# Four units of image 0 done among its small stages, ahead of the loop

### What does this kernel compute?

```python
# x: (8, 256, 128, 128) float32; wr: (256, 256); M = 7
xf = jnp.fft.fftshift(jnp.fft.fft2(x, norm='ortho'), axes=(-2, -1))
mag = jnp.abs(xf).mean(axis=1)
center = mag[:, h0:h0 + M, w0:w0 + M].reshape(B, M * M)
hid = jax.nn.relu(center @ w1 + b1)
params = hid @ w2 + b2                      # 3 numbers for each image
kern = _aniso_kernels(params)               # one 7x7 kernel for each image
stacked = jnp.concatenate([xf.real, xf.imag], axis=1)
filt = jax.vmap(conv_one)(stacked, kern)    # 7x7 convolution of the spectrum, zero-padded
real_f, imag_f = (filt[:, :C], filt[:, C:])
rr = jnp.einsum('bchw,oc->bohw', real_f, wr)
ii = jnp.einsum('bchw,oc->bohw', imag_f, wr)
out_f = jnp.fft.ifftshift(jax.lax.complex(rr, ii), axes=(-2, -1))
return jnp.fft.ifft2(out_f, norm='ortho').real + x
```

### What does the change do?

The first four units (eight tiles, instead of four tiles) are mixed in image 0's slots, and they are also projected, spread and weighed there. GpSimd adds their rows to `res` first; gamma is added to these sums afterwards, and the eight stores follow together. A second stretch ahead of the loop runs image 1's slots 0 to 15 with gamma's seven first spreads; the loop starts at unit 4. Only groups 0 to 3 of image 1 are projected by `first_project` in early slots; groups 4 to 7 go by the slots 39, 47, 55 and 59 that the later images use, and their loads stand behind the first mixing and residual loads.

```diff
@@ -33,6 +33,7 @@
 CENTRE_PAIRS = 25
 GLAG = 3
 EARLY = 4
+FIRST = FG + 4
 FRONT_PLACE = [[0, 1, 2, 3, 4, 5, 0, 1], [4, 5, 0, 1, 4, 5, 0, 1]]
@@ -104,9 +105,14 @@
 AT_TOTAL, AT_MAG, AT_CENTRE, AT_RAD, AT_HALF, AT_LAM, AT_EXPO, AT_EXP, AT_NORM, AT_CMAP = 5, 6, 7, 15, 16, 18, 19, 21, 22, 23
-FIRST_RAW = {6: 0, 9: 1, 12: 2, 14: 3, 17: 4, 19: 5, 21: 6, 25: 7}
-FIRST_TURN = {12: 0, 13: 1, 15: 2, 18: 3, 20: 4, 22: 5, 26: 6, 28: 7}
-FIRST_MIX = {33: 0, 40: 1, 50: 2, 58: 3}
+
+FIRST_RAW = {6: 0, 9: 1, 15: 2, 18: 3}
+FIRST_TURN = {12: 0, 13: 1, 17: 2, 20: 3}
+FIRST_MIX = {10: 0, 14: 1, 16: 2, 19: 3, 36: 4, 37: 5, 43: 6, 45: 7}
+FIRST_PROJECT = {30: 0, 33: 1, 41: 2, 47: 3}
+FIRST_SPREAD = {31: 0, 35: 1, 44: 2, 49: 3}
+
+FIRST_GAMMA = [(-3, -2), (-1, 0), (1, 2), (3,)]
 def a_order():
...
@@ -331,7 +337,7 @@
         def front_used(engine, b, g):
-            if b < 2:
+            if b * FG + g < FIRST:
                 engine.wait_ge(pre_mm, b * FG + g + 1)
             else:
                 engine.wait_ge(a_mm, at_a["raw", b, g] + 1)
@@ -375,19 +381,29 @@
                 if g == 5:
                     for dst, src in consts:
                         sp.dma_start(dst[:], src).then_inc(const_in, 16)
-            for g in range(6):
+            for g in range(2):
                 load_front(1, g)
             for t in range(XS):
                 load_mix(t)
-            for g in range(6, FG):
+            for g in range(2, 4):
                 load_front(1, g)
-            for t in range(RS):
+            for t in range(8):
+                load_res(t)
+            for t in range(4, 8):
+                load_mix(t)
+                load_front(1, t)
+            for t in range(8, 12):
+                load_mix(t)
+            for t in range(8, RS):
                 load_res(t)
             for t in range(TOTAL):
                 p, s = t // TILES, 2 * (t % TILES)
-                if RS <= t + 13 < TOTAL:
+                if t == 2 * EARLY:
+                    for k in range(RS, t + 13):
+                        load_res(k)
+                if 2 * EARLY <= t and t + 13 < TOTAL:
                     load_res(t + 13)
-                if t + XS < TOTAL:
+                if 2 * EARLY <= t and t + XS < TOTAL:
                     load_mix(t + XS)
                 if p + 2 < NB:
                     for at in (s, s + 1):
@@ -396,14 +412,27 @@
         @block_ctx.gpsimd
         def _(pool):
-            for t in range(TOTAL):
+            def add(t):
+                v = res[:, t % RS, :, :]
+                nc.gpsimd.tensor_tensor(v, v, zs[:, t % ZS, :, :], ALU.add).then_inc(r_add, 1)
+
+            def store(t):
+                n = ROWS * (t % TILES)
+                pool.dma_start(out[t // TILES, :, n:n + ROWS, :], res[:, t % RS, :, :]).then_inc(stored[t % RS], 16)
+
+            for t in range(2 * EARLY):
+                pool.wait_ge(y_set, 4 * (t + 1))
+                pool.wait_ge(xm_in[t % RS], 16)
+                add(t)
+            pool.wait_ge(gam_add, GI)
+            for t in range(2 * EARLY):
+                store(t)
+            for t in range(2 * EARLY, TOTAL):
                 pool.wait_ge(y_set, 4 * (t + 1))
                 pool.wait_ge(gam_add, GI * (t // 8 + 1))
-                v = res[:, t % RS, :, :]
-                nc.gpsimd.tensor_tensor(v, v, zs[:, t % ZS, :, :], ALU.add).then_inc(r_add, 1)
+                add(t)
                 pool.wait_ge(r_add, t + 1)
-                n = ROWS * (t % TILES)
-                pool.dma_start(out[t // TILES, :, n:n + ROWS, :], v).then_inc(stored[t % RS], 16)
+                store(t)
             for s in range(RS):
                 pool.wait_ge(stored[s], 16 * (TOTAL // RS))
@@ -422,7 +451,8 @@
                 bank_free("raw", b, g)
                 for a in range(2):
                     for j in range(4):
-                        last = mm(ps[32 * j:32 * j + 32, A, :], proj[:, a, :], xn[:, g % 2, :, 2 * j + a, :],
+                        last = mm(ps[32 * j:32 * j + 32, A, :], proj[:, a, :],
+                                  places[front_place(b, g)][:, :, 2 * j + a, :],
                                   start=(a == 0), stop=(a == 1))
                 last.then_inc(a_mm, 1)
...
@@ -457,8 +487,6 @@
                     pe.wait_ge(xc_in[t % XS], 16 * (t // XS + 1))
                 if t >= 1:
                     pe.wait_ge(z_sb, 2 * t - 1 + pair)
-                else:
-                    pe.wait_ge(pre_sb, 2 * FG)
                 for i in range(2):
                     n = 2 * pair + i
                     for h in range(CH):
@@ -475,6 +503,8 @@
                 b, first = divmod(8 * u, H)
                 pe.wait_ge(z_sb, 4 * u + 4)
+                if first == 0:
+                    pe.wait_ge(a_read, at_a["kn", b, 0] + 1)
                 if u >= 1:
                     pe.wait_ge(d_sb, u)
                 for e in range(2):
@@ -486,7 +516,10 @@
             def spread(u):
                 pe.wait_ge(d_sb, u + 1)
-                pe.wait_ge(gam_add, gam_before(u + 1))
+                if u == 0:
+                    pe.wait_ge(pre_beta, FIRST)
+                if u >= EARLY:
+                    pe.wait_ge(gam_add, gam_before(u + 1))
                 if u >= 1:
                     pe.wait_ge(y_set, 8 * u)
                 for e in range(2):
@@ -501,10 +534,7 @@
                 if chunk >= NB * 4:
                     return
                 b, ci = divmod(chunk, 4)
-                if u >= 1:
-                    pe.wait_ge(y_set, 8 * u)
-                if u == -GLAG:
-                    pe.wait_ge(pre_beta, 2 * FG)
+                pe.wait_ge(y_set, 8 * max(u, EARLY))
                 pe.wait_ge(a_read, at_a["gt", b, v] + 1)
                 if gam_before(u) > 0:
                     pe.wait_ge(gam_add, gam_before(u))
@@ -525,14 +555,19 @@
                         first_project(f, FIRST_RAW[s])
                     if s in FIRST_TURN:
                         first_turn(f, FIRST_TURN[s])
+                if f < NB:
+                    if s in AT_RAW and f * FG + AT_RAW[s] >= FIRST:
+                        front_project(f, AT_RAW[s])
+                    if s in AT_TURN and f * FG + AT_TURN[s] >= FIRST:
+                        front_turn(f, AT_TURN[s])
+                if f == 1:
+                    if s in FIRST_SPREAD:
+                        spread(FIRST_SPREAD[s])
                     if s in FIRST_MIX:
                         mix(FIRST_MIX[s], 0)
                         mix(FIRST_MIX[s], 1)
-                elif f < NB:
-                    if s in AT_RAW:
-                        front_project(f, AT_RAW[s])
-                    if s in AT_TURN:
-                        front_turn(f, AT_TURN[s])
+                    if s in FIRST_PROJECT:
+                        project(FIRST_PROJECT[s])
             def chain(q, s):
                 if s == AT_SPEC:
@@ -639,26 +674,30 @@
             pe.wait_ge(const_in, CONST_READY)
             pe.wait_ge(const_set, MEMSETS)
             clear_delta()
-            for u in range(-UNITS, NB * UNITS):
+            for s in range(SLOTS):
+                slot(-1, s)
+            for u in range(EARLY):
+                slot(0, 4 * u)
+                gamma_spread(FIRST_GAMMA[u][0])
+                slot(0, 4 * u + 1)
+                slot(0, 4 * u + 2)
+                for k in FIRST_GAMMA[u][1:]:
+                    gamma_spread(k)
+                slot(0, 4 * u + 3)
+            for u in range(EARLY, NB * UNITS):
                 p, s = u // UNITS, 4 * (u % UNITS)
-                if 2 * u >= EARLY:
-                    mix(2 * u, 0)
-                if u >= 1:
+                mix(2 * u, 0)
+                if u > EARLY:
                     spread(u - 1)
                 slot(p, s)
-                if 2 * u >= EARLY:
-                    mix(2 * u, 1)
+                mix(2 * u, 1)
                 slot(p, s + 1)
-                if 2 * u >= EARLY:
-                    mix(2 * u + 1, 0)
+                mix(2 * u + 1, 0)
                 slot(p, s + 2)
-                if 2 * u >= EARLY:
-                    mix(2 * u + 1, 1)
-                if u >= -GLAG:
-                    gamma_spread(u)
+                mix(2 * u + 1, 1)
+                gamma_spread(u)
                 slot(p, s + 3)
-                if u >= 0:
-                    project(u)
+                project(u)
             spread(NB * UNITS - 1)
         @block_ctx.scalar
...
@@ -702,6 +741,8 @@
                 act.wait_ge(d_mm, u + 1)
                 if u >= 2:
                     act.wait_ge(q_mm, u - 1)
+                else:
+                    act.wait_ge(pre_turn, FIRST)
                 copy(dsb[:, u % 2, :], ps[:, D, :]).then_inc(d_sb, 1)
             def chain(q, s):
...
@@ -973,8 +1020,11 @@
                 if chunk >= NB * 4:
                     return
                 if (v, i) == (0, 0):
-                    for t in range(8 * chunk, 8 * chunk + 8):
-                        dve.wait_ge(xm_in[t % RS], 16 * (t // RS + 1))
```

(54 more changed lines are left out.)

### What does the profiler show before the change?

One profiled execution on the slowest core, in us unless ns is written; L12 is line 12 of the kernel. 1 busy time (PEld: TensorE's weight loads), 2 busy tenths in 40 slices (PEclk: granted clock), 3 DMA queues, 4 the chain that ended last, 5 costly groups with the idle time before them and its releaser, 6 DMA issues.

```text
span 1771.8 us, 35892 instructions
## 1 busy us (share of the span) xinstructions
PE 1686.6 (95%) x14658; PEld 1221.3 (69%) x14658; DVE 1014.8 (57%) x2205; ACT 596.0 (34%) x1017; POOL 750.0 (42%) x516
## 2 busy tenths in 40 slices
PE   4778999999999999999999999999999999999995
PEld 1346777776776777677777777777677777777774
DVE  0044775557744677446864477545774568755552
ACT  1333333333333333333334333333333333232221
POOL 0002435444443444443443544444444444555555
PEclk8878999999999999999999999999999999999998
DMA  9982999888997889978999889989899777788863
GB/s 368 395 333 94 335 328 343 323 317 319 339 330 269 322 322 329 355 259 316 327 327 349 312 300 331 338 320 325 316 334 347 281 239 267 277 277 316 291 236 119
DMA packets 149580, 541.51 MB, mean 306 GB/s; under 512 B 17394, under 2 KB 17657, under 8 KB 149418
## 3 DMA queue, kind: packets, MB, share of 16 engines
q1 hardware_dynamic: 112554, 404.99, 65.1%
q0 software_dynamic: 36864, 134.23, 19.2%
HBM read 404.94 MB, written 134.22 MB: 304 GB/s over the span
## 4 chain that ended last, share of the span: by engine, by line
PE 86%; DMA 3%; POOL 2%; SPq 2%; DVE 2%; ACT 2%; issue 1%; DVEq 0%; POOLq 0%
PE ps L465 49%; PE ps L494 8%; PE ps L515 7%; PE ps L482 7%; PE ps L425 5%; PE ps L564 2%; POOL res L403 2%; DMA xn<-in_xn 2%; PE ps L452 1%; SPq L351 1%; PE ps L620 1%; DVE zs L968 1%; PE ps L629 1%; SPq L377 1%; PE ps L556 1%
## 5 line engine op out<-in xcount | busy, mean ns | idle before, releaser
L403 POOL TENSOR_TENSOR res<-res,zs 128x1024 f32<-128x1024 f32 x256 | 603.4, 2357 | 932.9 <-DVE zs L968 930.2
L465 PE MATMUL ps<-wrt_sb,xc 128*128 128x256 f32 x4096 | 979.9, 388 | 0.0
L465 PEld LDWEIGHTS ps<-wrt_sb,xc 128*128 128x128 f32 x4096 | 761.0, 192 | 171.3 <-issue 64.9
L981 DVE TENSOR_TENSOR res<-res,ps 128x512 f32<-128x512 f32 x512 | 317.5, 682 | 410.7 <-PE ps L515 356.2
L667 ACT ACTIVATE zs<-ps 128x512 f32<-128x512 f32 x512 | 305.5, 597 | 696.8 <-PE ps L465 692.2
L968 DVE SCALAR_TENSOR_TENSOR zs<-zs,wt,ps 128x256 f32<-128x256 f32 x1024 | 412.3, 475 | 213.7 <-PE ps L494 213.5
L406 POOL DMA_DIRECT2D out<-res x256 | 146.4, 572 | 80.8 <-POOL res L403 71.6
L494 PE MATMUL ps<-dsb,expand_sb 8*128 8x256 f32 x2048 | 147.5, 402 | 14.2 <-issue 12.7
L515 PEld LDWEIGHTS ps<-comb_sb,turned 32*128 32x128 f32 x4096 | 126.3, 186 | 45.1 <-issue 45.1
L515 PE MATMUL ps<-comb_sb,turned 32*128 32x128 f32 x4096 | 150.8, 283 | 2.7 <-DVE res L981 2.7
L667 ACT ACTIVATE dsb<-ps 128x512 f32<-128x512 f32 x144 | 86.0, 597 | 169.6 <-PE ps L482 103.3
(11 more groups left out here) (123 smaller groups left out, 672.0 us busy)
## 6 DMA issues: line engine op xcount, KB each, us to landing
xc<-in_xc SPq DMA_DIRECT2D x256, 512.0 KB, 5.3
res<-in_xm SPq DMA_DIRECT2D x256, 512.0 KB, 4.8
out<-res POOLq DMA_DIRECT2D x256, 512.0 KB, 5.2
xn<-in_xn SPq DMA_DIRECT2D x224, 512.0 KB, 7.1
res<-in_xn SPq DMA_DIRECT2D x32, 512.0 KB, 13.7
fold_sb<-in_fold SPq DMA_DIRECT2D x1, 448.0 KB
spread_m_sb<-in_spread_m SPq DMA_DIRECT2D x1, 448.0 KB
comb_sb<-in_comb SPq DMA_DIRECT2D x1, 256.0 KB
```

The lines of the kernel that those rows point to most:

```text
L403: nc.gpsimd.tensor_tensor(v, v, zs[:, t % ZS, :, :], ALU.add).then_inc(r_add, 1)
L465: last = mm(ps[:, pair, C * i:C * (i + 1)], xc[:, t % XS, h, P * n:P * (n + 1)], wrt_sb[:, h, :], start=(h == 0), stop=(h == CH - 1))
L981: tt(rows, rows, ps[:, 2 + i, :].rearrange("p (n o) -> p n o", o=OG), ALU.add).then_inc(gam_add, 1)
```

### What were the times without the change?

| | before |
|---|---|
| median of 3 launches | 1785.2 us (1778.14 to 1807.19) |
| profiled execution: its own time | 1773.64 us |
| profiled execution: its span | 1771.8 us |
| mean granted TensorE clock | 0.976 of full speed |
| TensorE busy | 1686.6 us (95%) |
| VectorE busy | 1014.8 us (57%) |
| GpSimd busy | 750.0 us (42%) |
| ScalarE busy | 596.0 us (34%) |
| DMA | 541.51 MB, mean 306 GB/s |

### What did the forecast say?

TensorE, busy 95% of the span, was taken as the bound. Image 0's small stages ending near 150 us, spreads of 25.5 and uncovered stages of 8 put unit 4 near 183 instead of 194: gain 11 us, 1774 us (1758 to 1790).

### Faster or slower?

Change in run time: +0.78%.

| | before | after |
|---|---|---|
| median of 20 launches | 1791.27 us (1778.14 to 1808.86) | 1803.09 us (1791.39 to 1813.68) |
| ratio of after to before | | 1.0078, 95% interval 1.0056 to 1.0100 |
| profiled execution: span | 1771.8 us | 1800.9 us |
| mean granted TensorE clock | 0.976 | 0.969 |
| unit 4's first mixing starts | 194.2 us | 209.8 us |

The change made the kernel slower by 0.8%: the ratio is worth 14 us (10 to 18; the medians of the table differ by 11.8). The forecast was 0.6% faster. Both kernels begin unit 4 (a unit is two tiles) with nearly the same work done and left, so the start of its mixing splits the span in two; before, only unit 3's spread (1.15 us of TensorE) and its weighing stand just behind that mark, and after just ahead of it. Up to the mark the change lost 15.6 us.

The account below looks back on a forecast made before the run.

Parts of the forecast that it names:

- the cost of what enters image 0's small stages: Before the loop: image 0's small stages were put to end at about 150 us, with nearly the same TensorE work entering them.
- the 15 us of weighings: Ahead of the loop: four weighings of eight VectorE instructions at 475 ns, 15 us, partly in the chain that makes gamma.
- the wait for DMA: Chain of waits up to 95.7 us: its 13.2 us of DMA should shrink, as half of image 1's groups move back.
- 25.5 us of spreads: Before unit 4: gamma's seven spreads, each 1.15 us of TensorE then 2.5 us of VectorE, 25.5 us in a row.
- 8 us of uncovered small stages: Before unit 4: image 1's small stages between gamma's spreads, 8 us uncovered; unit 4 then starts near 183 us.
- about 15 us of idle TensorE: Before the loop is full, 90 to 150 us: TensorE idle for about 15 of 60 us; this and the slow clock could be won.
- 26.7 us that the forecast let leave the loop: Loop start: units 2 and 3 are done ahead, so the time from 167.4 us to unit 4 at 194.2 leaves the loop.
- The other side: Before the loop: weighings delay gamma by 15 us, stores hold back residual loads; unit 4 near 206, 1797 us; no separate chance.

### Why was the prediction wrong?

The forecast was 1774 us (1758 to 1790), a gain of 11 us; the median came out at 1803.09 against 1791.27 before, ratio 1.0078 (1.0056 to 1.0100), a loss of 14 us (10 to 18).

The step that failed is the cost of what enters image 0's small stages, the chain of short steps that finds its 7x7 kernel and its gamma (a correction from the image's borders). The forecast put their end at about 150 us, where it was before, and they ended at 175.0. It counted it as a gain that half of image 1's projections no longer stand ahead of these stages, and put at nothing, without a reason, what they cost in the later place. It also let two more units of mixing enter the stages for nothing, and the 15 us of weighings that it named stand in none of its terms. From their first step on the stages took 116.2 us instead of 90.7; with the four projections in early slots again it was 98.6, so 17.6 us of the 25.6 go with the place of these projections and 7.9 with the early units.

**Main cause.** The four groups of image 1's projections that the change moved to later slots (places in the order of the small stages) cost 13.9 to 15.9 us there, and the kernel lost 14. The measure is the time from image 0's first small stage to the first matmul of unit 4, where the loop begins: 135.2 us before and 151.1 with the whole change. With those four groups left out it is 137.2, ratio 1.0002 (0.9972 to 1.0033). With them in early slots again, all work done and the four units still early, it is 135.2, ratio 1.0016 (0.9991 to 1.0042). The price is more than their 10.3 us of TensorE work at the faster level of its clock. In the late slots a group is a relay: TensorE projects, ScalarE copies, TensorE turns, ScalarE copies, all through one PSUM bank, with TensorE waiting 0.6 to 0.8 us at a change of hands and gamma's turns behind it; the four relays hold 15.8 us of the chain of waits. In the early slots the same groups partly filled idle time (9.8 us there fell to 5.0) and lengthened their stretch by 4.4 us. It takes both halves of the change: with the four units as before, the same late groups made the way to unit 4 only 1.6 us longer. There the late slots grew by 14.0 us, but the early slots that the groups left became 9.8 us shorter and the stretch behind the late ones 2.7; with the units early, the late slots grew by 22.0 us, and only 4.4 and 1.7 came back.

**The loads.** That the wait for DMA would shrink was right: its 13.2 us left the chain of waits. But the first slots still ended at 107.5 us, as before. With the groups late and the units as before they ended at 97.3: the room was there, and the four tiles of mixing took it. Nor are the later loads the cause: with only the loads moved back, unit 4 started at 212.0 us and the ratio was 1.0077.

**The stretch of gamma's spreads.** The forecast was 25.5 us of spreads, each with its additions on VectorE, in a row and 8 us of uncovered small stages, 33.5 us. Measured: 34.8. The sum held, but partly by luck, since its split did not: on the chain of waits through this stretch the spreads and their additions take 18.8 us and image 1's small stages most of the other 16. With three of the seven spreads taken out of it the stretch was still 30.8 us.

**The idle time to be won.** The forecast counted on about 15 us of idle TensorE from 90 to 150 us, and a gain of 11. Even with the groups early, the four early units bring unit 4 no sooner: image 0's stages become 7.9 us longer and the stretch behind them 8.0 us shorter. From image 0's first small stage to unit 4 idle time was 23.0 us before and is 22.0 so. The 120 to 150 us stretch did fill, but the two units moved ahead no longer stood between the small stages of image 1, where they had covered waits: behind image 0's stages idle time rose from 2.7 to 9.1 us. Of the 26.7 us that the forecast let leave the loop, the mixing, projecting and spreading of the early units were 19.8; the rest was mostly small stages of images 1 and 2 and gamma, which stay.

**The other side.** The way to a loss that the forecast named was near in size (unit 4 near 206 us, a loss of 12 us; measured 209.8 and 14) and wrong in its cause, so that nearness is luck. It blamed the weighings and the eight stores released together. Both are still there when the groups are early, and then nothing is lost. GpSimd's addition for the ninth tile starts 14.4 us later than before and that for the 25th 13.6, so the burst of stores added no delay in the loop's first units.

**The clock** had a share. From 107.5 to 175.0 us the changed kernel was granted 0.74 of full speed, against 0.85 in the same part with the groups early, and of the 15.9 us between the two, 7 are the same matmuls taking longer and 9 are idle time. With the groups left out the clock of this part was no higher, 0.70, and yet it took 51.0 us instead of 67.5: a low clock alone is not the loss. Behind waits of 1.68 and 0.78 us between short turns the projection of a late group took 3.64 us; the first late group, behind mixing without a gap and a wait of 0.87 us, took 1.92. The Trainium skill, in "TensorE: Matmul & The Clock Gate", section "Part 1: The HAM clock gate", says that "the default state is throttled, and activity releases the throttle". The trace agrees: 3.64 us behind the waits, 1.92 behind the mixing.

### What carries over to other kernels?

Work that is moved is charged where it arrives, at the price of that place: here ten microseconds of matmuls cost 14 to 16 in a dependent chain with one buffer, while in an earlier stretch with idle time they lengthened it by four. Before counting idle time as room, ask what the work in it was covering and whether two parts of a change claim the same room: here late groups alone delayed the loop by 1.6 us, early units alone by nothing, both by 15.9. To judge a change at the start of a long kernel, compare the start of the first work that both kernels have left to do, since the rest of the span can vary by as much as the change; and count from an event behind the first loads, since that start too moved by up to 2.2 us.

### What did the runs show of the hardware?

The rest of image 0's slots in the changed kernel, with TensorE busy for 55.7 of 67.5 us, was granted only 0.74 of full clock. A group of the same sixteen matmuls took 1.92 us in one late slot and 3.64 us in another, the two levels of 2.4 and 1.2 GHz; ahead of the slower one stood nothing but waits of 0.6 to 1.7 us between short matmuls.

The loop from unit 4 on, with nearly the same work in the same order, took 1577.6 to 1591.1 us in eight profiles, a spread of 0.9%, as large as the change measured here.
